# A gated delta-rule layer with an FFN on 8 cores: start-up written out engine by engine

## The diff under test

The rounds -3 to -1 of the loop are replaced, on every engine, by a list of calls (TensorE's list also covers round 0). The small loads move from ScalarE's queue to SyncE's, and the identity has a load of its own. Quad 0's q and R gate have PSUM banks of their own. The norms use `bn_stats` and `bn_aggr`, both roots come one after the other, and the exp/ln table is loaded right behind them. One `far` and one `far_half` of quad 1 move from GpSimd to VectorE. Quad k's loop from round 0 (TensorE: 1) is as before. Uncut, the diff also takes the FFN's calls for the old rounds out of the bodies.

```diff
-FFN_PLACES = {(-3, "k"): ("up", 1), (-3, "r"): ("up", 2), (-2, "norms"): ("up", 3),
-              (-2, "q"): ("h1", 0), (-2, "k"): ("h1", 1), (-2, "a"): ("h1", 2),
-              (-1, "g4"): ("h1", 3), (-1, "p3"): ("h1", 4), (-1, "p4"): ("h1", 5), (-1, "v"): ("h1", 6), (-1, "q"): ("h1", 7),
-              (LAST - 2, "k"): ("h2", 0), (LAST - 2, "a"): ("h2", 1), (LAST - 2, "r"): ("h2", 2),
+FFN_PLACES = {(LAST - 2, "k"): ("h2", 0), (LAST - 2, "a"): ("h2", 1), (LAST - 2, "r"): ("h2", 2),
...
+            sp.dma_start(ident, consts[:, M_ID:M_ID + P]).then_inc(s["ld_ident"], 16)
+            sp.dma_start(cols[:, :], cols_in).then_inc(s["ld_cols"], 16)
...
+            load_weights(0)
+            sp.dma_start(cst[:, M_BD:], consts[:, M_BD:]).then_inc(s["ld_const"], 16)
+            sp.dma_start(wbg[:, :], wbg_in).then_inc(s["ld_bg"], 16)
+            for h in range(2):
+                sp.dma_start(bbg[hd[h], :], bbg_in[h].partition_broadcast(DH)).then_inc(s["ld_bg"], 16)
             sp.dma_start(w1[:, :], w1T).then_inc(s["ld_up"], 16)
             sp.dma_start(w2[:, :], w2T).then_inc(s["ld_up"], 16)
-            load_weights(0)
...
-            for k in range(-3, LAST + 3):
+            blocks_out(0, 0)
+            blocks_out(0, 1)
+            lanes_in(0)
+            keys_out(0)
+            blocks_out(1, 0)
+            blocks_out(1, 1)
+            lanes_out(0)
+            lanes_in(1)
+            keys_in(0)
+            keys_out(1)
+            for k in range(0, LAST + 3):
...
+            def q_bank(n):
+                return PR1 if n == 0 else PA1
+            def r_bank(n):
+                return PR0 if n == 0 else PA1
...
+            project_k(0)
+            project_a(0)
+            project_r(0)
+            project_q(0)
+            norms(0)
             first_layer(0)
-            for k in range(-3, LAST + 3):
+            beta_gamma()
+            first_layer(1)
+            project_v(0)
+            project_k(1)
+            project_q(1)
+            for g in range(3):
+                products(0, g)
+            first_layer(2)
+            for g in range(3, OPS):
+                products(0, g)
+            project_a(1)
+            first_layer(3)
+            project_r(1)
+            norms(1)
+            project_v(1)
+            second_layer(0, 0)
+            second_layer(0, 1)
+            project_k(2)
+            second_layer(0, 2)
+            project_q(2)
+            second_layer(0, 3)
+            second_layer(1, 0)
+            products(1, 0)
+            products(1, 1)
+            project_a(2)
+            second_layer(1, 1)
+            products(1, 2)
+            products(1, 3)
+            project_r(2)
+            second_layer(1, 2)
+            products(1, 4)
+            products(1, 5)
+            second_layer(1, 3)
+            norms(2)
+            project_v(2)
+            project_k(3)
+            project_q(3)
+            level0_nx(0, 0)
+            level0_nx(0, 1)
+            project_a(3)
+            level0_zd(0, 0)
+            level0_zd(0, 1)
+            project_r(3)
+            level1_nx(0, 0)
+            level1_nx(0, 1)
+            for k in range(1, LAST + 3):
...
-            def norm(i, src, cen, tmp, dst):
-
-                def bc(col):
-                    return col.unsqueeze(2).to_broadcast([P, NBLK, DM])
-
-                mean, var, std, rstd = (st[:, k * NBLK:(k + 1) * NBLK] for k in range(4))
-                src, cen, tmp, dst = (v3(t[:, :], NBLK) for t in (src, cen, tmp, dst))
-                link(dve.tensor_reduce(mean, src, axis=AX.X, op=ALU.add))
-                link(dve.tensor_scalar(mean, mean, 1.0 / DM, None, ALU.mult))
-                link(dve.tensor_tensor(cen, src, bc(mean), ALU.subtract))
-                link(dve.tensor_tensor(tmp, cen, cen, ALU.mult))
-                link(dve.tensor_reduce(var, tmp, axis=AX.X, op=ALU.add))
-                dve.tensor_scalar(var, var, 1.0 / DM, None, ALU.mult).then_inc(s["stat_ready"], 1)
-                dve.wait_ge(s["rstd_sq"], i + 1)
-                link(dve.reciprocal(rstd, std))
-                dve.tensor_tensor(dst, cen, bc(rstd), ALU.mult).then_inc(s["xn_ready"], 1)
+            def statistics():
+                for n in range(NBLK):
+                    ins = dve.bn_stats(st[:, 4 * NBLK + 6 * n:4 * NBLK + 6 * (n + 1)], xa[:, n * DM:(n + 1) * DM])
+                link(ins)
+                for n in range(NBLK):
+                    ins = dve.bn_aggr(st[:, 2 * n:2 * n + 2], st[:, 4 * NBLK + 6 * n:4 * NBLK + 6 * (n + 1)])
+                ins.then_inc(s["stat_ready"], 1)
+            def normed(dst, src, rstd, mean):
+                for n in range(NBLK):
+                    c = slice(n * DM, (n + 1) * DM)
+                    if mean:
+                        ins = dve.tensor_scalar(dst[:, c], src[:, c], st[:, 2 * n:2 * n + 1], rstd[:, n:n + 1], ALU.subtract, ALU.mult)
+                    else:
+                        ins = dve.tensor_scalar(dst[:, c], src[:, c], rstd[:, n:n + 1], None, ALU.mult)
+                ins.then_inc(s["xn_ready"], 1)
...
+            statistics()
+            dve.wait_ge(s["rstd_sq"], 1)
+            link(dve.reciprocal(rstd, std))
             link(dve.tensor_tensor(var, var, rstd, ALU.mult))
             dve.tensor_tensor(var, var, rstd, ALU.mult).then_inc(s["stat_ready"], 1)
+            normed(xc, xa, rstd, mean=True)
+            dve.wait_ge(s["xn_ready"], 1)
+            dve.wait_ge(s["rstd_sq"], 2)
+            link(dve.reciprocal(rstd, std))
+            normed(sq, xc, rstd, mean=False)
             dve.tensor_tensor(acc[:, :], xa[:, :], xc[:, :], ALU.add).then_inc(s["acc_init"], 1)
-            dve.wait_ge(s["rstd_sq"], 2)
-            link(dve.reciprocal(rstd, st[:, 2 * NBLK:3 * NBLK]))
-            dve.tensor_tensor(v3(sq[:, :], NBLK), v3(xc[:, :], NBLK), rstd.unsqueeze(2).to_broadcast([P, NBLK, DM]), ALU.mult).then_inc(s["xn_ready"], 1)
             dve.wait_ge(s["ld_cols"], 16)
...
+            clamp_s(0)
+            clamp_r(0)
+            running_sums(0, 0)
+            running_sums(0, 1)
+            norm_k(0)
+            from_anchors(0)
             gate_clamp(0)
             add_bias()
+            operands_k(0)
+            operands_prev(0)
+            own_half(0)
+            operands_q(0)
+            beta_sigmoid()
+            mask_products(0, 0)
             hidden(0)
+            mask_products(0, 1)
+            mask_products(0, 2)
+            mask_products(0, 3)
+            scale_blocks(0, 0)
+            mask_products(0, 4)
+            mask_products(0, 5)
+            scale_blocks(0, 1)
             gate_clamp(1)
-            for k in range(-3, LAST + 3):
+            clamp_s(1)
+            hidden(1)
+            clamp_r(1)
+            running_sums(1, 0)
+            gate_clamp(2)
+            running_sums(1, 1)
+            norm_k(1)
+            far(dve, 1)
+            from_anchors(1)
+            hidden(2)
+            operands_k(1)
+            operands_prev(1)
+            own_half(1)
+            far_half(dve, 1)
+            operands_q(1)
+            gate_clamp(3)
+            hidden(3)
+            clamp_s(2)
+            mask_products(1, 0)
+            mask_products(1, 1)
+            running_sums(2, 0)
+            clamp_r(2)
+            mask_products(1, 2)
+            mask_products(1, 3)
+            scale_blocks(1, 0)
+            norm_k(2)
+            running_sums(2, 1)
+            mask_products(1, 4)
+            mask_products(1, 5)
+            scale_blocks(1, 1)
+            from_anchors(2)
+            operands_q(2)
+            for k in range(0, LAST + 3):
...
+                if n == 0:
+                    far_half(pool, 0)
...
-            for t in AS[:2] + AR:
+            pool.memset(rst[:, :], 1.0)
+            for t in [lane_id, lane_x, XF, Xc] + AS[:2] + AR:
                 pool.memset(t[:, :], 0.0)
-            pool.memset(rst[:, :], 1.0)
-            pool.memset(Xc[:, :], 0.0)
-            for t in [lane_id, lane_x, XF]:
-                pool.memset(t[:, :], 0.0)
-            pool.wait_ge(s["acc_init"], 1)
-            pool.wait_ge(s["xnT_ps"], 2)
-            pool.memset(AS[2][:, :], 0.0)
             pool.drain().then_inc(s["zeroed"], 1)
             pool.wait_ge(s["zeroed"], 1)
             pool.memset(rst[:, 0:2 * T:C], 0.0)
             pool.memset(lane_id[:, 0:BASE * BASE:BASE + 1], 1.0)
             pool.drain().then_inc(s["ready"], 1)
-            pool.wait_ge(s["ready"], 1)
-            for k in range(-3, LAST + 3):
+            pool.wait_ge(s["acc_init"], 1)
+            pool.wait_ge(s["xnT_ps"], 2)
+            pool.memset(AS[2][:, :], 0.0)
+            pool.drain().then_inc(s["last_zeroed"], 1)
+            pool.wait_ge(s["last_zeroed"], 1)
+            far(pool, 0)
+            against_state(0)
+            against_state(1)
+            small_inverses(0)
+            far(pool, 2)
+            against_state(2)
+            far_half(pool, 2)
+            small_inverses(1)
```

(185 more changed lines are left out.)

## What the kernel has to compute

```python
xn = layernorm(x)
# attention, on layernorm(xn) * ln_w + ln_b, which gives q, k, v and the gates
for t in range(256):                       # per sequence and head; S, R are 64 x 64
    kn = k / max(norm(k), 1e-12)
    r = clip(v - S.T @ kn, -1, 1)
    S = alpha[:, None] * S
    S = S + beta * outer(kn, v - S.T @ kn)
    R = aR[:, None] * R
    R = R + gamma * outer(kn, r - R.T @ kn)
    o = S.T @ q + R.T @ q
attn = o @ Wo.T + xn
# FFN, ternary weights with a scale per column
h = silu((xn @ w1) * s1) * ((xn @ w2) * s2)          # 128 -> 512
h = gelu((h @ h1) * sh1); h = gelu((h @ h2) * sh2)   # 512 -> 512 -> 512
out = x + attn + (h @ w3) * s3                       # 512 -> 128
```

## Baseline

| | us |
|---|---|
| median of 3 runs (lowest, highest) | 355.29 (354.51, 358.38) |
| profiled execution, its own time | 355.39 |
| span of its slowest core | 353.6 |
| busy: TensorE matmul / VectorE | 293.8 / 231.8 |
| busy: ScalarE / GpSimd | 137.4 / 158.7 |
| granted TensorE clock, mean of that core | 0.955 |

### One profiled run, no edit

One profiled execution on the slowest core, in us unless ns is written; L12 is line 12 of the kernel. 1 busy time (PEld: TensorE's weight loads), 2 busy tenths in 40 slices (PEclk: granted clock), 3 DMA queues, 4 the chain that ended last, 5 costly groups with the idle time before them and its releaser, 6 DMA issues.

```text
span 353.6 us, 14338 instructions; the slowest of 8 cores (347.6 to 353.6 us)
## 1 busy us (share of the span) xinstructions
PE 293.8 (83%) x6184; PEld 233.5 (66%) x6184; DVE 231.8 (66%) x493; ACT 137.4 (39%) x279; POOL 158.7 (45%) x313
## 2 busy tenths in 40 slices
PE   0398769967389879999999979999999999998875
PEld 0254326536276767798788858878876877788765
DVE  0527686678262888599869839986984664336562
ACT  1257746459523443363355334443721300100100
POOL 9000712688927365735737461764656004400000
PEclk9999898999566989999999999999999999999999
DMA  6710000300440523043126633321340323131000
GB/s 165 242 64 0 2 2 3 77 26 2 75 134 2 135 48 105 5 76 102 39 49 133 144 132 63 82 70 32 62 137 2 62 60 94 32 66 30 4 17 17
DMA packets 46126, 22.92 MB, mean 65 GB/s; under 512 B 36208, under 2 KB 42992, under 8 KB 46064
## 3 DMA queue, kind: packets, MB, share of 16 engines
q1 hardware_dynamic: 45472, 21.70, 25.1%
q10 hardware_dynamic: 592, 0.30, 0.5%
HBM read 13.94 MB, written 8.06 MB: 62 GB/s over the span
## 4 chain that ended last, share of the span: by engine, by line
PE 62%; DVE 12%; POOL 8%; DMA 7%; issue 6%; ACT 3%; SPq 2%; ACTq 0%; DVEq 0%; POOLq 0%
PE bank L525 8%; PE bank L429 4%; PE bank L543 4%; POOL lane_x L1260 3%; PE bank L555 3%; POOL lane_t L1257 3%; PE bank L567 3%; PE bank L641 3%; PE bank L579 2%; PE bank L669 2%; PE bank L490 2%; PE bank L705 2%; PE bank L606 2%; DMA xa<-in_x 2%; PE bank L628 2%
## 5 line engine op out<-in xcount | busy, mean ns | idle before, releaser
L1257 POOL TENSOR_TENSOR lane_t<-lane_n,lane_x 128x15 f32<-128x15 f32 (+7 forms) x120 | 36.2, 302 | 50.8 <-DMA lane_n<-n_dram 41.9
L525 PE MATMUL bank<-kq,Kt 64*64 64x64 f32 (+1 forms) x1024 | 44.6, 235 | 1.4 <-DVE AS L996 1.0
L1260 POOL TENSOR_TENSOR lane_x<-lane_x,lane_t 128x15 f32<-128x15 f32 (+7 forms) x120 | 41.2, 344 | 9.4
L525 PEld LDWEIGHTS bank<-kq,Kt 64*64 64x64 f32 x1024 | 39.9, 137 | 7.2 <-issue 7.1
L1214 POOL TENSOR_TENSOR dk<-cum 128x512 f32<-128x512 f32 x8 | 8.6, 1076 | 57.9 <-DVE cum L937 57.9
L1448 ACT ACTIVATE oS<-bank 128x512 f32<-128x512 f32 x8 | 4.8, 598 | 50.8 <-PE bank L693 50.8
L1083 DVE TENSOR_TENSOR yS<-bank,betas 128x128 f32<-128x128 f32 x32 | 9.1, 283 | 22.8 <-PE bank L606 22.6
L1430 ACT ACTIVATE kend<-Kt,ek 128x64 f32<-128x64 f32 x96 | 23.7, 335 | 0.0
L996 DVE COPY_PREDICATED AS<-cst,bank 128x384 f32<-128x384 int32 x32 | 18.6, 583 | 5.6 <-PE bank L525 5.4
L937 DVE TENSOR_TENSOR_SCAN cum<-rst,dk 128x512 f32<-128x512 f32 x16 | 19.6, 1226 | 2.4 <-ACT dk L1379 2.4
L1230 POOL TENSOR_TENSOR KQF<-efull,kn 128x768 f32<-128x768 f32 x8 | 17.6, 2198 | 5.4 <-ACT efull L1404 5.4
(11 more groups left out here) (157 smaller groups left out, 793.1 us busy)
## 6 DMA issues: line engine op xcount, KB each, us to landing
k_dram<-kend SPq DMA_DIRECT2D x8, 384.0 KB, 2.5
kend_in<-k_dram SPq DMA_DIRECT2D x32, 96.0 KB, 2.6
wt<-in_win SPq DMA_DIRECT2D x4, 640.0 KB, 8.6
XF<-x_dram SPq DMA_DIRECT2D x32, 64.0 KB, 2.6
lane_n<-n_dram SPq DMA_DIRECT2D x16, 124.0 KB, 3.0
x_dram<-lane_x SPq DMA_DIRECT2D x16, 124.0 KB, 2.3
hw<-in_h1T SPq DMA_DIRECT2D x1, 1024.0 KB, 14.3
n_dram<-AS SPq DMA_DIRECT2D x32, 32.0 KB, 1.8
```

The costliest lines, as they stand in the source:

```text
L525: ins = pe.matmul(v3(dst[hd[h], o:o + kinds * C], kinds)[:, :, i * SUB:(i + 1) * SUB], Kt[n % 2][hd[h], m * 96 + i * SUB:m * 96 + i * SUB ...
L1257: pool.tensor_tensor(tv, lane_n[:, m * SUB + m + 1:m * SUB + BASE].unsqueeze(2).to_broadcast([L, rows, m + 1]), xv[:, m, 0:m + 1].unsqueez ...
L1260: pool.tensor_tensor(xv[:, m + 1:, 0:m + 1], xv[:, m + 1:, 0:m + 1], tv, ALU.subtract).then_inc(s["lane_step"], 1)
```

## Expected

TensorE was taken to set the pace once the pipeline is full, so entry into the steady loop decides: 355.3 us less 7 for the earlier substitution and 1 for quad 1's earlier lanes gives 347 us, range 337 to 354.

## On the chip

Run time went up by 4.6%.

The kernel became slower: 374.06 us median (370.0 to 397.27) against 356.45 us (354.51 to 358.38) of the kernel before on the same chip. The ratio is 1.0456, 95% interval 1.039 to 1.0521. The value of 397.27 comes from a disturbed execution that the ratio leaves out: without it the mean is 372.7 us, and the loss 16.3 us.

A forecast was written before the change was run, and what follows sets the result against it.

The forecast's parts named there:

- Entering the steady loop is the mark: TensorE's first product on the inverses, at 96.28 us before; about 257 us of unchanged work lie behind it.
- The start, 3 to 4 us from the norms: Norms, 9.6 us from x's arrival to the turned, scaled copy: statistics instructions, early second root, hidden table load save 3 to 4.
- Quad 0's scores at 32 to 35 us: Quad 0's first score products, at 53.69 us before, start at 32 to 35 us, 20 us earlier.
- Quad 1's k at 54 to 57 us, 11 us from there to the substitution: Quad 1's k normed at 54 to 57 us; GpSimd's substitution of quad 0 starts near 66, 6 to 7 us earlier.
- From the substitution to the mark 15.9 + 7.7 us: GpSimd's substitution of quad 0, 15.9 us, and its result's trip through DRAM to TensorE, 7.7 us, both stay.
- The way to the slower side, 358 us: Inverses queued after quad 1's masked blocks and ScalarE stopping at the second FFN gate put the mark 3 us later: 358 us.

## Review

### Why the prediction was wrong

I had forecast 347 us, in a range of 337 to 354, and the kernel took 374.06 us.

**What set the loss.** The main cause is the order of calls written out for the first quads, in which an engine waits for an instruction that another engine's list puts far back. The largest case: ScalarE stood idle for 15.0 us, from 28.9 to 43.9 us, for one clamp of the FFN's gate that takes VectorE 0.42 us. That clamp had been put behind all the masks of quad 0, and quad 1's q, gates and norms stood behind it in ScalarE's list. With that clamp alone moved up the kernel took 363.09 us instead of 374.06. With a second clamp moved up as well it took 360.96. With these two, quad 2's gates and norms ahead of quad 1's scores, and the inverses first in the queue it took 354.68, so that the loss against the kernel before (356.3 us on that chip) is gone. With the old order of calls and only the new loads and norms it took 353.58, so that the new start is no part of the loss. The Trainium skill says in "TensorE: Matmul & The Clock Gate", under "Architectural detail", that ScalarE and VectorE take their instructions strictly in order. The traces agree: in the kernel after, quad 1's q was ready for ScalarE at 30.1 us and was copied at 45.22, right behind the gate's logarithm and exponential.

**Entering the steady loop is the mark: right.** I had taken the time from TensorE's first product on the inverses to the end as fixed, about 257 us on the slowest core. By the medians of the eight cores 257.4 us remained before, 254.0 after, and 251.0 to 257.0 in the six variants, while the mark itself lay between 91.2 and 111.3 us.

**The start, 3 to 4 us from the norms: right in kind, and too large.** On the two profiled cores the turned and scaled copy was ready 6.0 us earlier, but 4.0 of it because x arrived at 4.06 us instead of 8.08, which I had not forecast. The core that I had read was the latest of its eight: by the medians x arrived 1.7 us earlier. The norms themselves gave 1.9 us on the profiled cores, from 9.6 us behind x's arrival to 7.7; their statistics take VectorE 1.25 us where the mean, centring, square and sum took 3.3. With the start alone changed the mark came 2.6 us earlier by the medians (93.8 to 91.2), and the kernel took 353.58 us, 2.6 less.

**Quad 0's scores at 32 to 35 us: right.** They began at 33.11 us, and between 32.5 and 33.1 on all cores.

**Quad 1's k at 54 to 57 us, 11 us from there to the substitution: the first term was wrong.** It was normed at 60.21 us, and the substitution started 10.2 us later, at 70.41. I had counted quad 1's chain as if ScalarE came to it once quad 0 was done. Its wait for the clamp delayed quad 1's q to 45.22 us. TensorE, ready at 42.1, then stood for 3.8 us and lost its clock: the four matmuls after it took 2.07 us at a granted clock of 0.50, against 1.13 us at 1.00 in the run with both clamps moved. With only this clamp moved, k was normed at 54.00 us. The 10.2 us from k to the substitution are near the 11 that I had put.

**From the substitution to the mark 15.9 + 7.7 us: this step failed, and it is the bulk of the error.** I had put GpSimd's substitution of quad 0 at 15.9 us and the way of its result through DRAM to TensorE at 7.7, both as before. The substitution took 12.2 us and ended at 82.62. The mark came 29.5 us after that, not 7.7. I had put it at 89.6 us (66 + 15.9 + 7.7), and it came at 112.1: 21.8 us of the difference lie in this way, 4.4 in the substitution's start, and its shorter length took 3.7 off. I took the trip of the inverses as what TensorE waits for, because on the core that I had read it was: TensorE stood for 2.3 us on that transfer at the mark. But ScalarE's copy of quad 2's v came only 5 us ahead of the mark there, with quad 3's q projection of 2.08 us hanging on it:

```profile
81.61 0.67 DVE L928 SCALAR_TENSOR_TENSOR kn<-erel,bank 128x512 f32<-128x512 f32 x1
...
91.27 0.58 ACT L1395 ACTIVATE vt<-bank 128x512 f32<-128x512 f32 x1
...
91.90 2.08 PE L476 MATMUL bank<-xhT,wt 128*128 128x256 f32 x4 [4.63 <-ACT vt L1395]
```

So this second chain had a slack of only 2.3 us, and of 0 to 3.1 us on the eight cores (on two of them TensorE did not wait for the inverses at all). I gave it no term. In the kernel after, the late clamps and the place of quad 2's gates and norms behind quad 1's scores made it the longer one. By the medians quad 2's k was normed at 95.5 us instead of 80.9; at 86.6 with both clamps moved, at 86.6 with quad 2's gates and norms ahead of quad 1's scores and the inverses first in the queue, and at 77.1 with all of these. That the inverses did not hold TensorE is shown by the run with only the queue's order changed: they left at 81.76 us instead of 102.06, and TensorE still came to them at 111.22. In the kernel after and in all five variants of its lists TensorE went from quad 3's q projection to the inverses without a wait, on every core.

**The way to the slower side, 358 us.** I had named two things there: the queue that sends the inverses last, and ScalarE stopping at the second FFN gate. The second is the largest single cause: moving its clamp gave 9 us by the ratios, 11 by the medians, where I had given the two together 3. The first shows no effect that its intervals can tell (370.1 us against 374.06). The 3 us were worked out from no row, and I gave slower a chance of 0.07.

### What to carry to other kernels

When the order of an in-order pipeline is rewritten, follow each engine's new list for calls that wait on something placed late in another engine's list: a 0.4 us instruction in the wrong place held one engine for 15 us and cost some 10 us of time. List every chain that ends within a few microseconds of the point where the steady loop begins, not only the one that ended last: here the chain that decided afterwards had 0 to 3 us of slack before. Read such a point on all cores: the profiled core of the kernel before came there 2.5 us behind the median of the eight, and a gain read against it alone is too large by that. An early start of the first unit is worth nothing by itself; by the medians of the cores quad 0's scores came 18.4 us earlier here, and the steady loop began 17.5 us later.

### What the runs showed of the hardware

- Waits came with a lower clock of TensorE behind them. With the FFN's first late clamp in place its granted clock was 0.70 of full from 33 to 58 us and 0.77 from 58 to 80; with it moved up 0.84 and 0.87. After a stand of 3.8 us four matmuls took 2.07 us at a granted clock of 0.50, and the same four 1.13 us at 1.00 in the run with both clamps moved, a factor of 1.8, near the two between the 1.2 and 2.4 GHz levels.
- x's 256 KB, loaded from 0.74 us on, were there between 3.5 and 4.8 us on the eight cores in each kernel with all loads in one queue. With loads of ScalarE's queue beside it they were there between 4.4 and 8.1 us. The Trainium skill says in "Trainium Kernel Development and Optimization", under "Key Constraints", that DMAs issued from several engines run on the same 16 DMA engines and interleave. The later arrivals are in keeping with that, but no run here changed the queue alone, and three of the eight cores had x by 4.8 us with both queues too.
- Statistics of four blocks of 128 x 128 took VectorE 0.87 us, and their aggregation 0.38 us.
- The same subtraction, on 128 x 512, took VectorE 0.68 us for quad 1 and GpSimd 1.07 us for the quads around it.
